# A four-layer convolution and attention kernel: another load order at its head, another split of work and stores in its last stage

### Which function is being tuned?

```python
def L0(x, mask, w1, w2, w3):          # grouped convolutions, 4 groups
    out = relu(gconv(x * m1, w1, 0))  # 256 -> 64 channels, 1x1
    out = relu(gconv(out * m2, w2, 1))# 64 -> 64, 3x3
    out = gconv(out * m2, w3, 0)      # 64 -> 256, 1x1
    return relu(out + x)
def L1(z, W_down):                    # whole-tensor normalisation, then rank 8 gain
    x = (z - mean(z)) * rsqrt(var(z) + 1e-6)
    return z + 0.3 * W_down.T @ (W_down @ x)
def L2(x, Wt, Wp, Wg, Wz, gamma, beta):   # attention over the 1024 points
    t, p, g = Wt @ x, Wp @ x, Wg @ x
    y = softmax(t.T @ p) applied to g
    z = Wz @ y
    return batchnorm(z) * gamma + beta + x
def L3(x, Wt, Wp, Wg, Wz, gn_w, gn_b):
    t, p, g = Wt @ x, Wp @ x, Wg @ x
    att[o] = alpha[o] * sum(p ** o * g)           # o = 0, 1, 2
    y = sum over o of att[o] * alpha[o] * t ** o
    z = Wz @ y
    mu, var = mean(z), mean((z - mu) ** 2)        # over the whole tensor
    return (z - mu) * rsqrt(var + 1e-5) * gn_w + gn_b + x
```

### What does the change do?

At the head, `pack_a` carries w1 in block-diagonal form already (400 columns instead of 304), and goes first in SP's queue, with x's second half behind it; x's first half goes through ACT's queue. DVE no longer builds `w1bd`, and builds all six blocks of the 3x3 weights before it reads the first convolution's result. PE puts a quarter of the residual between and behind the two halves of the first convolution, where half of it came behind both. ACT casts `w2_h` behind the first shifted copy. In the second layer, the last gain products of G2 come behind the first score tile. In the last stage, quarter 1 of z is computed early and squared on ACT, and `gram` is applied to three quarters only; `xg` moves from ACT to POOL; ACT subtracts the mean in three whole banks (before: two banks and two quarters); DVE makes six output quarters and POOL two; each quarter is a 128 KB store of its own, six in SP's queue and two in ACT's (before: four of 128 KB and two of 256 KB, all in SP's).

```diff
-WARM_START, WARM_CONV1, WARM_GRAM, WARM_BN, WARM_Z3 = 9, 1, 3, 5, 6
+WARM_START, WARM_CONV1, WARM_GRAM, WARM_BN, WARM_Z3 = 7, 2, 3, 5, 6
...
-        Z3_PIECES = [(m, qs(2 * h + c)) for h in range(2) for m in range(KT) for c in range(2)]
+        Z3_SQUARED = [(m, qs(1)) for m in range(KT)]
+        Z3_PIECES = Z3_SQUARED + [(m, qs(2 + c)) for m in range(KT) for c in range(2)] + [(m, qs(0)) for m in (1, 0)]
+        U_PIECES = (0, 2, 3)
...
-        OUT_PIECES = [(0, qs(0), "dve"), (0, qs(1), "dve"), (1, qs(0), "dve"), (1, qs(1), "dve"),
-                      (0, qs(2), "dve"), (0, qs(3), "pool"), (1, qs(3), "pool"), (1, qs(2), "dve")]
-        STORES = [(0, qs(0)), (0, qs(1)), (1, qs(0)), (1, qs(1)), (0, hs(1)), (1, hs(1))]
-        Z3_EARLY, Z3_BEFORE_SUMS = 1, 3
+        OUT_DVE = [(0, qs(2)), (0, qs(3)), (1, qs(2)), (1, qs(3)), (1, qs(0)), (1, qs(1))]
+        OUT_POOL = [(0, qs(0)), (0, qs(1))]
+        Z3_EARLY, Z3_BEFORE_SUMS = 2, 3
...
         def _(sp):
-            for k in range(KT):
-                sp.dma_start(x_sb[:, k, :], x[ms(k), :]).then_inc(x_in[k], 16)
+            sp.dma_start(pa[:, :], pack_a).then_inc(pa_in, 16)
+            sp.dma_start(x_sb[:, 1, :], x[ms(1), :]).then_inc(x_in[1], 16)
...
-            for m, c in STORES:
...
+            for n, (m, c) in enumerate(OUT_DVE):
+                sp.wait_ge(o_dve, n + 1)
                 sp.dma_start(out[ms(m), c], o_sb[:, m, c]).then_inc(out_done, 16)
...
         def _(pool):
...
+            pool.wait_ge(gb_done, 1)
+            pool.wait_ge(x3_ready, len(X3_PIECES))
+            pool.wait_ge(y3_ready, len(Y3_PIECES))
+            for m in range(KT):
+                nc.gpsimd.tensor_scalar(xg[:, m, :], x3[:, m, :], gb[:, m:m + 1], 1.0, ALU.add, ALU.mult).then_inc(xg_ready, 1)
+
             pool.wait_ge(gnve_done, 1)
             nc.gpsimd.tensor_tensor(gn_rs[:, :], gn_ve[:, :], mhalf[:, 0:1], ALU.pow).then_inc(gnrs_done, 1)
...
         def _(act):
-            act.dma_start(pa[:, :], pack_a).then_inc(pa_in, 16)
+            act.dma_start(x_sb[:, 0, :], x[ms(0), :]).then_inc(x_in[0], 16)
...
+            act.wait_ge(pad_zero, 4)
+            shifted(c1_h, c1h_ready, 2, c1h2_ready)
             act.wait_ge(w2t_in, 16)
             nc.scalar.copy(w2_h[:, :, :], w2t_sb[:, :, :]).then_inc(w2h_ready, 1)
-            act.wait_ge(pad_zero, 4)
-            shifted(c1_h, c1h_ready, 2, c1h2_ready)
...
-            act.wait_ge(gb_done, 1)
-            for m in range(KT):
-                nc.scalar.activation(xg[:, m, :], x3[:, m, :], ACT.Identity, bias=gb[:, m:m + 1]).then_inc(xg_ready, 1)
...
+            for n, (m, c) in enumerate(Z3_SQUARED):
+                act.wait_ge(z3_done, n + 1)
+                nc.scalar.activation(gpp[:, qs(n)], z3_at(m, c), ACT.Square, accum_out=yu_sum[:, 3 + n:4 + n]).then_inc(zsq_done, 1)
...
             act.wait_ge(gnsum_done, 1)
-            for m in range(KT):
-                act.wait_ge(z3_done, 1 + Z3_PIECES.index((m, qs(1))))
-                nc.scalar.activation(bank(Z3 + m), bank(Z3 + m), ACT.Identity, bias=gn_nm[:, 0:1]).then_inc(zc_done, 1)
+            for m, h in ((0, 1), (1, 1), (1, 0)):
+                act.wait_ge(z3_done, 1 + Z3_PIECES.index((m, qs(3 * h))))
+                nc.scalar.activation(bank(Z3 + KT * h + m), bank(Z3 + KT * h + m), ACT.Identity, bias=gn_nm[:, 0:1]).then_inc(zc_done, 1)
...
-            for m in range(KT):
-                act.wait_ge(z3_done, 1 + Z3_PIECES.index((m, qs(3))))
-                nc.scalar.activation(zn[:, m, qs(3)], z3_at(m, qs(3)), ACT.Identity, scale=gn_s[:, m:m + 1],
+            act.wait_ge(z3_done, len(Z3_PIECES))
+            for m, c in OUT_POOL:
+                nc.scalar.activation(zn[:, m, c], z3_at(m, c), ACT.Identity, scale=gn_s[:, m:m + 1],
                                      bias=gn_b[:, m:m + 1]).then_inc(zn_done, 1)
-                nc.scalar.activation(z3_at(m, qs(2)), z3_at(m, qs(2)), ACT.Identity, bias=gn_nm[:, 0:1]).then_inc(zc_done, 1)
+            for n, (m, c) in enumerate(OUT_POOL):
+                act.wait_ge(o_pool, n + 1)
+                act.dma_start(out[ms(m), c], o_sb[:, m, c]).then_inc(out_done, 16)
...
         def _(dve):
-            nc.vector.memset(w1bd[:, :], 0.0).then_inc(w1_zero, 1)
...
-            nc.vector.tensor_copy(w1v[0:MID, :, 0:OC], w1c[0:MID]).then_inc(w1_ready, 1)
-            nc.vector.tensor_copy(w1v[MID:P, :, OC:2 * OC], w1c[MID:P]).then_inc(w1_ready, 1)
...
-            high_blocks = expand(w2bd_h, w2c_h[:, :])
-            for _ in range(2):
-                next(high_blocks).then_inc(w2bdh_ready, 1)
+            for i in expand(w2bd_h, w2c_h[:, :]):
+                i.then_inc(w2bdh_ready, 1)
             low(w2c_l[:, :], w2c, w2c_h[:, :]).then_inc(w2cl_ready, 1)
...
+            for i in expand(w2bd_l, w2c_l[:, :]):
+                i.then_inc(w2bdl_ready, 1)
...
-            next(high_blocks).then_inc(w2bdh_ready, 1)
-            next(low_blocks).then_inc(w2bdl_ready, 1)
...
-            yu_piece(3)
-
-            dve.wait_ge(yu_done, 4)
+
+            dve.wait_ge(yu_done, 3)
+            dve.wait_ge(zsq_done, len(Z3_SQUARED))
...
         def _(pe):
+            conv1(0)
             pe.wait_ge(id_ready, 1)
-            mm(bank(CONV3), ident[:, :], x_sb[:, 0, hs(0)], start=True, stop=False, skip_group_check=True)
+            residual(0)
+            conv1(1)
+            residual(1)
             keep_warm(WARM_CONV1, WARM_BANK[0])
...
-            for h in range(2):
-                project_gain(G2, GCOL, h).then_inc(g2_done, 1)
...
             scores(0)
+            for h in range(2):
+                project_gain(G2, GCOL, h).then_inc(g2_done, 1)
             scores(1)
...
                 for m, c in Z3_PIECES[first:last]:
                     pe.wait_ge(y3_ready, 1 + Y3_PIECES.index(c))
+                    if c == qs(0):
+                        pe.wait_ge(zsq_done, m + 1)
                     mm(z3_at(m, c), wz3_sb[:, ms(m)], y3[:, c], start=True, stop=True, skip_group_check=True).then_inc(z3_done, 1)
```

More of the change, by code:

```diff
@@ L36 @@
 ALPHA2 = [(2.0 * GAMMA) ** o / math.factorial(o) * BETA for o in range(ORDER + 1)]
-A_W1, A_MASK, A_W2 = 0, KT * OC, KT * OC + MC * MC
+A_W1, A_MASK, A_W2 = 0, KT * MID, KT * MID + MC * MC
 A_W3 = A_W2 + TAPS * OC
@@ L92, in build @@
         bm4 = sb("bm4", [P, G])
-        w1bd = sb("w1bd", [P, KT * 96])
         bm8s = sb("bm8s", [P, 8])
@@ L178, in build @@
         y_sum = sb("y_sum", [P, 4])
-        yu_sum = sb("yu_sum", [P, 4])
+        yu_sum = sb("yu_sum", [P, 5])
         y_scaled = sb("y_scaled", [P, 4])
@@ L214, in build @@
         WARM_BANK = (5, 1, 3)
-        w1c = pa[:, A_W1:A_W1 + KT * OC].rearrange("p (k o) -> p k o", k=KT)
+        w1bd = pa[:, A_W1:A_MASK]
         maskc = pa[:, A_MASK:A_MASK + MC * MC]
@@ L244, in build @@
             sem(s) for s in ("warm_zero", "mask_step", "id_ready", "bm_ready", "bms_ready", "const_ready"))
-        w1_zero, w1_ready, w2ch_ready, w2cl_ready, w2bdh_ready, w2bdl_ready, w3_ready = (
-            sem(s) for s in ("w1_zero", "w1_ready", "w2ch_ready", "w2cl_ready", "w2bdh_ready", "w2bdl_ready", "w3_ready"))
+        w2ch_ready, w2cl_ready, w2bdh_ready, w2bdl_ready, w3_ready = (
+            sem(s) for s in ("w2ch_ready", "w2cl_ready", "w2bdh_ready", "w2bdl_ready", "w3_ready"))
         w2h_ready, w2l_ready, w3h_ready, w3l_ready = (sem(s) for s in ("w2h_ready", "w2l_ready", "w3h_ready", "w3l_ready"))
@@ L282, in build @@
         gns_done, gb_done, gnb_done, xg_ready = sem("gns_done"), sem("gb_done"), sem("gnb_done"), sem("xg_ready")
+        zsq_done = sem("zsq_done")
         zc_done, zn_done, o_dve, o_pool, out_done = (sem(s) for s in ("zc_done", "zn_done", "o_dve", "o_pool", "out_done"))
@@ L292, in z3_at @@
             return ps[:, Z3 + 2 * h + m, c.start - h * HALF:c.stop - h * HALF]
-        OUT_PIECES = [(0, qs(0), "dve"), (0, qs(1), "dve"), (1, qs(0), "dve"), (1, qs(1), "dve"),
-                      (0, qs(2), "dve"), (0, qs(3), "pool"), (1, qs(3), "pool"), (1, qs(2), "dve")]
-        STORES = [(0, qs(0)), (0, qs(1)), (1, qs(0)), (1, qs(1)), (0, hs(1)), (1, hs(1))]
-        OUT_DVE, OUT_POOL = ([(m, c) for m, c, adder in OUT_PIECES if adder == a] for a in ("dve", "pool"))
-        Z3_EARLY, Z3_BEFORE_SUMS = 1, 3
+        OUT_DVE = [(0, qs(2)), (0, qs(3)), (1, qs(2)), (1, qs(3)), (1, qs(0)), (1, qs(1))]
+        OUT_POOL = [(0, qs(0)), (0, qs(1))]
+        Z3_EARLY, Z3_BEFORE_SUMS = 2, 3
         W_PRODUCTS = 3 * NT
@@ L327, in _ @@
             sp.dma_start(wz3_sb[:, :], wz3t).then_inc(wz3_in, 16)
-            for m, c in STORES:
[L330 to L335, removed]
+            for n, (m, c) in enumerate(OUT_DVE):
+                sp.wait_ge(o_dve, n + 1)
                 sp.dma_start(out[ms(m), c], o_sb[:, m, c]).then_inc(out_done, 16)
-            sp.wait_ge(out_done, len(STORES) * 16)
+            sp.wait_ge(out_done, (len(OUT_DVE) + len(OUT_POOL)) * 16)
         @block.gpsimd
@@ L600, in _ @@
```

(59 more changed lines are left out.)

### Where does the old version spend its time?

How to read it: one execution, slowest core, us unless ns; L and a number is a source line. 1 busy time by engine, 2 the same in 40 slices (tenths; PEclk the granted TensorE clock), 3 DMA queues, 4 the chain that set the end, 5 groups by cost and what they waited for, 6 DMA issues and landing times.

```text
span 89.9 us, 1344 instructions
## 1 busy us (share of the span) xinstructions
PE 81.8 (91%) x452; PEld 62.9 (70%) x452; DVE 65.7 (73%) x155; ACT 51.8 (58%) x97; POOL 32.1 (36%) x48
## 2 busy tenths in 40 slices
PE   3989999999999989999999999999998999999400
PEld 1323857687488868889899999999847888488200
DVE  5767983994695883997477588856899979694930
ACT  4253260994358579996985869700037537796620
POOL 6912356697208006804787725000040000002240
PEclk9999999999999999999999999999999999999985
DMA  2899000000000000000000000000000000000183
GB/s 36 323 396 322 0 0 0 0 0 0 0 4 7 0 0 0 0 0 0 7 4 0 0 0 0 0 7 0 0 0 0 0 0 0 0 0 0 58 299 113
DMA packets 2278, 3.54 MB, mean 39 GB/s; under 512 B 224, under 2 KB 1760, under 8 KB 2272
## 3 DMA queue, kind: packets, MB, share of 16 engines
q1 hardware_dynamic: 2128, 3.31, 10.3%
q10 hardware_dynamic: 144, 0.16, 0.7%
HBM read 2.42 MB, written 1.05 MB: 39 GB/s over the span
## 4 chain that ended last, share of the span: by engine, by line
PE 77%; DVE 8%; DMA 5%; ACT 3%; issue 1%; POOL 1%; ACTq 0%; DVEq 0%
PE ps L1127 13%; PE ps L1206 10%; PE ps L1109 8%; PE ps L1094 7%; PE ps L950 6%; DMA pa<-in_pack_a 5%; PE ps L1086 4%; PE ps L993 3%; PE ps L994 3%; PE ps L999 3%; PE ps L1252 2%; PE ps L983 2%; PE ps L939 2%; PE ps L1041 2%; DVE bn_st L795 2%; PE ps L930 2%
## 5 line engine op out<-in xcount | busy, mean ns | idle before, releaser
L746 DVE TENSOR_REDUCE nmx<-ps 128x1 f32<-128x1024 f32 x8 | 9.8, 1223 | 5.5 <-PE ps L1094 5.4
L524 ACT CAST et_h<-ps 128x512 fp32r<-128x512 f32 x16 | 8.6, 590 | 3.4 <-PE ps L1109 2.9
L630 DVE TENSOR_TENSOR et_l<-ps,et_h 128x512 fp32r<-128x512 f32 x16 | 10.2, 683 | 0.4 <-ACT et_h L524 0.4
L518 ACT ACTIVATE ex<-ps,nmx 128x1024 f32<-128x1024 f32 x8 | 9.1, 1133 | 1.7 <-DVE nmx L746 1.7
L930 PE MATMUL ps<-warm 128*128 128x512 bf16 x24 | 7.8, 467 | 1.4 <-POOL warm L342 1.4
L1109 PE MATMUL ps<-ident,ex 128*128 128x128 f32 x64 | 8.4, 274 | 0.0
L1109 PEld LDWEIGHTS ps<-ident,ex 128*128 128x128 f32 x64 | 7.3, 141 | 1.0 <-issue 0.2
L422 POOL TENSOR_TENSOR v<-x_sb,z 128x512 f32<-128x512 f32 x4 | 5.2, 1308 | 5.1 <-ACT x_sb L530 5.0
L1086 PE MATMUL ps<-p_h,t_h 128*128 128x512 f32 x16 | 6.6, 414 | 0.3 <-ACT ex L518 0.3
L1094 PE MATMUL ps<-p_l,t_h 128*128 128x512 f32 x16 | 6.3, 393 | 0.0
L1094 PE MATMUL ps<-p_h,t_l 128*128 128x512 f32 x16 | 6.3, 391 | 0.0
(11 more groups left out here) (204 smaller groups left out, 207.2 us busy)
## 6 DMA issues: line engine op xcount, KB each, us to landing
x_sb<-in_x SPq DMA_DIRECT2D x2, 512.0 KB, 4.4
out<-z SPq DMA_DIRECT2D x4, 128.0 KB, 2.0
out<-z SPq DMA_DIRECT2D x2, 256.0 KB, 2.5
w2t_sb<-in_w2t SPq DMA_DIRECT2D x1, 384.0 KB, 5.5
w3t_sb<-in_w3t SPq DMA_DIRECT2D x1, 384.0 KB, 5.8
pb<-in_pack_b SPq DMA_DIRECT2D x1, 164.0 KB, 4.9
pa<-in_pack_a ACTq DMA_DIRECT2D x1, 152.0 KB, 4.2
wz_sb<-in_wz2t SPq DMA_DIRECT2D x1, 128.0 KB, 5.3
```

Of the source, the lines that this page charges most:

```text
L518: nc.scalar.activation(ex[:, i % 2, :], pair(SCORE[i]), ACT.Exp, bias=nmx[:, i:i + 1], accum_out=rsum[:, i:i + 1]).then_inc(ex_done, 1)
L524: nc.scalar.copy(et_h[:, b * HT:(b + 1) * HT, ms(i)], bank(TRANS + b).rearrange("p (j n) -> p j n", j=HT)).then_inc(eth_ready, 1)
L630: return nc.vector.tensor_tensor(dst, src, as32(high), ALU.subtract)
L746: nc.vector.tensor_reduce(nmx[:, i:i + 1], pair(SCORE[i]), axis=AX.X, op=ALU.max, negate=True).then_inc(mx_done, 1)
```

### How fast was the old version?

| what | value |
|---|---|
| median of 3 runs | 92.08 us (91.71 to 92.48) |
| the profiled execution's own time | 91.88 us |
| its span in the trace | 89.9 us |
| mean granted clock of TensorE, as a share of full speed | 0.983 |
| PE busy | 81.8 us (91%) |
| DVE busy | 65.7 us (73%) |
| ACT busy | 51.8 us (58%) |
| POOL busy | 32.1 us (36%) |

### What did the forecast say?

PE was taken to bound the kernel almost everywhere (77% of the chain of waits). From 92.08 us, 0.3 for the head, 0.2 for the middle and 1.0 for the end came off: 90.6 us, range 89.6 to 91.9.

### Faster or slower?

New time over old: 1.0188, so slower.

| what | before | changed |
|---|---|---|
| median | 92.06 us (91.71 to 92.48, 4 runs) | 93.88 us (93.47 to 94.46, 4 runs) |
| ratio to before | | 1.0188, 95% interval 1.0128 to 1.0248 |
| the profiled execution's own time | 91.88 us | 93.83 us |
| its span | 89.9 us | 92.1 us |

The account below looks back on a forecast made before the run.

Parts of the forecast that it names:

- PE bounds the kernel almost everywhere: Whole kernel: PE makes up 77% of the chain of waits, so head and middle pay only where they close PE's waits.
- the last stage is a chain of small steps: End of the kernel: small steps over all engines, and then the stores, set the time there.
- the head gains 0.3 us: Head: block builds run before the image; the 3x3 convolution starts about 0.5 us later but without a stop, net 0.3 us.
- a wait for DVE: Head, 3x3 convolution: PE stood 0.47 us waiting for DVE's low part, behind two block builds of about 0.56 us.
- the second layer gains 0.2 us: Middle: first scores no longer stand behind two gain products, about 0.46 us; ACT's G2 copy costs part, 0.2 us gained.
- the end gains 1.0 us: Last stage and stores: DVE's last output about 0.5 us earlier and a shorter last store, 0.5 us more.
- DVE's earlier last output: Last stage: with six passes without a wait DVE ends about 0.5 us earlier, including 0.3 us from one pass fewer.
- a last store of 2.0 us in place of 2.5 us: End: the last store is 128 KB, 2.0 us, where it was 256 KB, 2.5 us, gaining 0.5 us.
- The way to the other side: Late x, six blocks delaying the convolution 1.1 us, POOL holding up the power 0.5 us: about 93.0 us; slower, chance 0.10.

### Why was the prediction wrong?

The main cause of the measured outcome: the change takes two of the nine spare matmuls away that PE runs while the inputs load. They then end at 4.54 us instead of 5.25 us, PE stands 0.73 us before the first convolution instead of 0.30 us (x's first half also landed later, at 5.14 us instead of 4.8 us), and in most runs TensorE stays at its lower level, 1.2 GHz, until past 10 us. The first convolution took 1.98 us for half of its records, where 1.94 us had been enough for all of them, and the 3x3 convolution behind it ended at 16.55 us instead of 13.94 us. With nine spare matmuls put back in the changed kernel it took 92.13 us, the same as before (ratio 1.000, 0.996 to 1.004), instead of 93.88 us. In the kernel before, going from nine to seven alone put five of ten runs at 93.30 to 93.72 us and left five at 91.67 to 92.04 us.

The loss is a chance, not a certainty. The changed kernel, run sixteen times in all, took 93.08 to 94.46 us eleven times and 91.49 to 92.24 us five times. In a trace of a lower run PE had stood 1.00 us and yet ran the first convolution at the upper level (1.08 us for half of the records), as the clock had risen during the last spare matmul: the seven took 3.02 us instead of 3.17 us. So the stop costs where it comes ahead of the rise. In two traces it did, with 0.73 and 0.88 us (the second of the kernel before with seven spare matmuls), and the rise came only past 10 us. In all four traces with nine it came before the first convolution or inside it. With seven begun 1.28 us later, so that no stop followed, it came near 6 us, and eight of ten runs stayed at 91.93 to 92.82 us; why two took 93.17 and 93.32 us is open. The granted clock reads 1.00 in this stretch of all eight traces; the level was read from the spacing of the records, about 0.5 us or 0.24 us for 512 columns, and the 0.22 us of the spare ones once it had risen. That other runs without a trace belong to the same two cases is inferred from their times.

The Trainium skill's page "TensorE: Matmul & The Clock Gate", in its part on the clock gate, has TensorE start at 1.2 GHz and go to 2.4 GHz once it has been active, at a point that moves from run to run, as it depends on when the first matmul comes relative to a free-running watch. The two traces of one program agree that the point moves: the rise came before the first convolution in one and past 10 us in the other. The same passage puts the price of this ramp below 1% of a typical span; here the two groups lie 1.93 us apart (93.94 and 92.01 us), about 2%, and the measurement decides.

Point by point:

- *That PE bounds the kernel almost everywhere, and the last stage is a chain of small steps.* Right: PE was busy for 91% of the span in both kernels, and was 77% of the chain of waits before and 75% after.
- *That the head gains 0.3 us, since the 3x3 convolution starts 0.5 us later but then loses no 0.47 us to a wait for DVE.* This is the step that failed. The forecast counted DVE's work and the loads, and left out the number of spare matmuls, which the diff shows; that term measured about 1.9 us in 11 of 16 runs. The rest of it failed by less. The 0.47 us was idle time of PE's weight loads, most of it beside matmuls still running. The 3x3 convolution became shorter by only 0.2 us (5.09 us instead of 5.30 us, and 5.07 us in the run at the upper level). Where it came so late that nearly all its operands were ready, in the kernel before with seven spare matmuls, it took 4.8 us. So about 0.3 us of waits are left, and in the trace it is POOL's shifted copy that it waits for. It did start 0.63 us later in that run (9.27 us instead of 8.64 us), near the forecast 0.5 us, but not for the block builds: DVE was done with them and waited for the first convolution's result, 2.41 us in the trace with the late rise. What holds that result back, apart from the clock, is the residual quarter between the convolution's halves, about 0.6 us of PE. With both quarters moved behind it and nine spare matmuls the kernel took 91.47 us, 0.5 us less than before (ratio 0.9954, 0.9928 to 0.9981). In the run at the upper level the changed kernel's 3x3 convolution ended at 14.33 us, 0.39 us later than before.
- *That the second layer gains 0.2 us, since the first scores no longer wait for two gain products.* Right: from the end of the 3x3 convolution to the coefficients of the last layer (`cf`) it took 62.94 us, where it had been 63.14 us. All eight traces say so: 62.92 to 62.94 us in the five with the new order, 63.13 to 63.15 us in the three with the old.
- *That the end gains 1.0 us, half of it by DVE's earlier last output and half by a last store of 2.0 us in place of 2.5 us.* Wrong by its size. DVE's outputs ended 0.39 us earlier, near the forecast 0.5 us. But the end moved to two quarters that go through ACT, POOL and a store in ACT's queue: POOL ended 0.83 us after DVE, so the last output came 0.44 us later than before, counted from `cf`. And both store times were medians: the last store of before took 3.0 us, that of the changed kernel 2.3 us in one trace and 2.8 us in the other, and 2.8 us in the kernel with the new last stage alone. From these traces the end gains 0.2 us with a last store of 2.3 us and loses 0.2 us with one of 2.8 us. By its times, the kernel with the new last stage alone took 91.50 us, by the ratio 0.3 us faster than before, with an interval from 0.6 us faster to no difference.
- *The way to the other side: about 93.0 us, with a late x, slow blocks and a power held up by POOL.* The number was near, by luck, since the reasons were not. x's first half did land 0.4 us later, but the first convolution began earlier than before, at 5.27 us instead of 5.54 us; its harm was to lengthen PE's stop. DVE's blocks were done before they were needed. POOL's two passes ended at 84.83 us, and the power ran from 84.92 us to 85.47 us, at the same distance from `cf` as before less 0.1 us.

Without the clock's loss the parts nearly cancel: 0.4 us lost in the head, 0.2 us gained in the second layer, 0.3 us in the last stage by the times. The five lower runs at a ratio of 0.9971 (0.993 to 1.0012) agree with that.

### What carries over to other kernels?

Count spare matmuls as part of the critical path: set their number by when the last of them ends against when the first real matmul can begin, and do it again whenever a load or a wait at the head moves. Idle time in a row of PE's weight loads need not be a stop of PE of that length: look at the matmuls' own rows, or at a layer's length from first matmul to last. Where a program's times fall in two groups, compare a trace of each group before averaging them; four runs in one group say little of the other. At an end that several engines share, forecast the engine that finishes last after the change, not the one that did before, and take the last store's own time instead of a median.

### What did the runs show of the hardware?

- One program had TensorE at its upper level from 5.39 us on in one run, and only past 10.2 us in another, with stops of 1.00 us and 0.73 us before. In the first the rise came ahead of the stop, in the second it had not. The price was 1.9 us between the groups. With nine spare matmuls the four traces have stops of at most 0.51 us, and the level rose by the first convolution at the latest: at most 0.4 us was lost. The highest of the 22 runs of the two changed kernels with nine was 92.69 us, and of the 54 runs of the kernel before beside them 92.97 us.
- The granted clock in the profile's rows was 1.00 while the records came at half pace (about 0.5 us for 512 columns, against 0.24 us). It did not show this level; the spacing of equal records must be looked at beside it.
- The last store of the kernel took 3.0 us of 256 KB before, and 2.3 to 2.8 us of 128 KB with the new last stage, where the medians of stores of these sizes were 2.5 us and 2.0 to 2.2 us.
- POOL took 1.12 us for a pass over 1024 columns in the last stage beside a busy DVE, whose passes over 256 columns stayed at 0.42 us.
